# Order alone: z ahead of squares, residual ahead of z's split, and an MLP pair between two state sums

## The chip, the cores and the metric

The kernel runs on the 8 cores of one Trainium2 chip. Each core takes 2 of the 16 batch rows and works alone; no core waits for another. The metric is the device time of one execution in microseconds (us), that of the slowest core. Engines are named as in the profile: PE multiplies matrices, DVE and ACT are the vector and scalar engines, POOL and SP issue most transfers here.

## What is computed

The reference normalises x over its 256 channels and adds two branches to x. One is a time mix with a recurrent state per head (16 heads of 16), the other an MLP of 256 to 1024 to 256 with dequantised weights. Cut to what matters:

```
xn  = layernorm(x);  xx = shifted(xn) - xn
m   = tanh((xn + xx*maa_x) @ w1) @ w2            # five mixes: w, k, v, r, g
x_f = xn + xx*(maa_f + m_f)
r, k, v = x_r @ W_r, x_k @ W_k, x_v @ W_v;  g = silu(x_g @ W_g)
w   = decay + tanh(x_w @ dw1) @ dw2
y_t = r_t . (S + u * k_t v_t);   S = S * exp(-exp(w_t)) + k_t v_t      # along T = 512
att = (group_norm(y) * gamma + beta) * g @ W_o
z   = layernorm(xn) * gamma2 + beta2
mlp = xn + 0.5 * (silu(z @ w_fc1 + b1) @ w_fc2 + b2)
out = x + att + mlp
```

Inputs are 16 x 512 x 256 in float32, and so is the output.

## The kernel before

A core's 2 x 512 tokens are cut into four units of 256 tokens (u = 0 to 3; units 0 and 1 are the halves of one batch row). The state is carried in steps of 8 tokens: within a block of 8 the products are made by DVE (inside_first, inside_last), across blocks by one scan (`scan`), and `times_r` (line 1336, four groups for each unit) multiplies the states by r into `z_buf`, which PE sums in `sum_y` (line 638).

Each engine has one queue, written out by hand as a list of calls in its block: PE from line 718, ACT from line 1012, DVE from line 1397. In the loop over s the engines do the second half of unit s (state, MLP), the first half of unit n = s + 1 (mixes, projections) and the last part of unit q = s - 1 (group norm, output). Semaphores tie the queues together; within a queue the order is as written.

The results of PE lie in a ring of 7 PSUM banks. `tiles()` (line 62) lists all 124 tiles in the order in which PE fills them; tile number i takes bank i modulo 7, so that PE may fill it only when tile i - 7 has been read (`bank_free`, line 235). A reader is known by a running count over ACT or over DVE, so ACT and DVE have to read their tiles in the order of the list too.

The calls that matter here:
- `mixes(n)` on PE (line 506): eight products into four banks, after waiting for all four banks; then ACT's `mix` (line 879) takes them out, two activations for each, and DVE's `scale_mix` (line 1213) multiplies them by xx. POOL then adds xnT to each by an accumulating transfer (line 444).
- `mlp_in(u, f)` on PE (line 615): a pair of hidden slices, twelve matmuls at line 474, from hT_hi and hT_lo; ACT's `mlp_silu` (line 987) takes it out.
- `z_turn(n)` on PE transposes the normalised tokens, ACT's `z(n)` (line 857) writes hT and hT_hi in four activations, DVE's `split_z(n)` (line 1153) writes hT_lo = hT - hT_hi.
- `rises(u)` on PE (line 597): 128 small matmuls from `vx` (four ACT copies, line 935) and `kt_sb` into four banks; ACT's `odd_rises` and DVE's `even_rises` take them out ahead of the scan.
- `inside_first(u)` on DVE (line 1260) reads the three score tiles: sc0 at lines 1270 and 1271, sc1 at line 1274, sc2 at line 1277.
- `residual(q)` on DVE (line 1175) adds the second bias (line 1182), for q = 0 an early output too (line 1189), and releases SP's store of the unit; `squares(s)` on ACT (line 965) squares y for `group_var` on PE.

Ahead of the loop, PE's list for the end of unit 0 reads

```
keys_by_token(1)
values_by_token(1)
sum_y(0, 2)
sum_y(0, GROUPS - 1)
```

and each pass of the loop begins with `mixes(n)`, then `mlp_in(s, 0)`, then `rises(s)`.

Of the kernel before, what the change touches and what calls it, by code (L numbers as in the profile page):

```python
# [52 lines left out]
MIXES = ["mv", "mw", "mk", "mr"]  # L53
FCS = [f"fc{f}" for f in range(0, FT, 2)]
# [3 lines left out]
RISES = [f"rise{r}" for r in range(STRIPES)]  # L58
# [3 lines left out]
def tiles():  # L62

    def of(u, *names):
        return [(name, u) for name in names]

    last = UNITS - 1
    order = of(0, "xn", "w1", *MIXES, "v") + of(1, "xn") + of(0, "td", "mg", "dw", "k", "r")
    order += of(1, "w1") + of(0, "g") + of(1, *MIXES) + of(2, "xn") + of(0, *SCORES, "kt", "vt", "z")
    order += of(1, "v", "td") + of(0, *RISES) + of(1, "k", "mg", "dw", "r")  # L70
    order += of(0, FCS[0]) + of(1, "g") + of(0, *FCS[1:3]) + of(2, "w1") + of(0, FCS[3]) + of(1, "z") + of(0, EARLY[0]) + of(1, *SCORES) + of(1, "kt", "vt")
    for s in range(1, last):
        n, q = s + 1, s - 1
        if s > 1:
            order += of(s, "kt", "vt")
        order += of(n, *MIXES) + of(s, FCS[0], *RISES, FCS[1]) + of(q, "var") + of(s, FCS[2])
        if n < last:
            order += of(n + 1, "xn")
        order += of(s, FCS[3])
        if q == 0:  # L80
            order += of(q, EARLY[1])
        order += of(n, "v", "td", "k") + of(q, "rstd") + of(n, "mg", "dw", "r") + of(q, *OUTS) + of(n, "g", "z")
        if n < last:
            order += of(n + 1, "w1")
        order += of(n, *SCORES)
    s, q = last, last - 1
    order += of(s, "kt", "vt", FCS[0]) + of(q, "var") + of(s, *RISES, *FCS[1:]) + of(q, "rstd")
    return order + of(q, *OUTS) + of(s, "var", "rstd")
# [23 lines left out]
def time_mix_and_mlp(nc, x, vectors, time_maa_w1, time_maa_w2, decay_w1, decay_w2, w_proj, w_o,  # L112
                     fc1_q, fc1_s, fc2_q, fc2_s, fc2_b, out):
    ctx = ExitStack()
    with ctx:
# [352 lines left out]
        def _(pe):  # L468
# [8 lines left out]
            def half(a):  # L477
                return slice(a * TU, (a + 1) * TU)
# [136 lines left out]
            def mlp_in(u, f):  # L615

                if f == 0:
                    pe.wait_ge(z_split, u + 1)
                    if u == 0:
                        pe.wait_ge(fc_ready, 1)  # L620
                fill(f"fc{f}", u, [p for k in range(2) for p in sum_of(half(k), [
                    (w[:, c, (f + k) * P:(f + k + 1) * P], h[:, c]) for c in range(CT)
                    for w, h in ((fc1_hi, hT_hi), (fc1_hi, hT_lo), (fc1_lo, hT_hi))])])

            def sum_y(u, g):

                pe.wait_ge(z_done, u * GROUPS + g + 1)
                if g == 0:
                    need(pe, y_ready, u)
                    if u == 0:  # L630
                        pe.wait_ge(gathers_ready, 1)
                z = z_of(u, g)
                for lo in range(2):
                    k = 2 * (g % 2) + lo
                    for a in range(CT):
                        for i in range(2):
                            rows = slice((a * 2 + i) * TM, (a * 2 + i + 1) * TM)
                            last = nc.tensor.matmul(y_ps[rows, g // 2], gather[:, k], z[:, i * 2 + lo, a],  # L638
                                                    start=(k == 0), stop=(k == STRIPES - 1))
                last.then_inc(ysum_done, 1)  # L640
# [118 lines left out]
            keys_by_token(1)  # L759
            values_by_token(1)  # L760
            sum_y(0, 2)
            sum_y(0, GROUPS - 1)
            for s in range(1, UNITS - 1):
                n, q = s + 1, s - 1
                if s > 1:
                    keys_by_token(s)
                    values_by_token(s)
                mixes(n)
                mlp_in(s, 0)
                rises(s)  # L770
                mlp_in(s, 2)
                group_var(q)
                mlp_in(s, 4)
                if n + 1 < UNITS:
                    xn_turn(n + 1)
                mlp_in(s, 6)
                if q == 0:
                    early_mlp(1)
                project(n, V_, "v")
                decay_rank(n)  # L780
                sum_y(s, 0)
                project(n, K_, "k")
                group_rstd(q)
                decay_out(n)
                sum_y(s, 1)
                project(n, R_, "r")
                sum_y(s, 2)
                output(q, 0)
                sum_y(s, 3)
                output(q, 1)  # L790
                project(n, G_, "g")
                z_turn(n)
                if n + 1 < UNITS:
                    rank(n + 1)
                scores(n)
# [26 lines left out]
        def _(act):  # L822
# [106 lines left out]
            def values_by_token(u):  # L929

                filled("vt", u)
                if u == 0:
                    act.wait_ge(masks_ready, 1)
                for i in range(HERE):
                    last = activation(vx[:, i].rearrange("p t c -> p (t c)"), bank("vt", u), ACT.Copy,  # L935
                                      scale=here[:, i:i + 1])
                last.then_inc(act_drained, 1)
# [16 lines left out]
            def gates(n):  # L954
                filled("g", n)
                if n >= len(g_sb):
                    act.wait_ge(yg_ready, n + 1 - len(g_sb))
                activation(g_sb[n % len(g_sb)][:, :, :], pair("g", n), ACT.Silu).then_inc(act_drained, 1)  # L958
# [28 lines left out]
            def mlp_silu(u, f):  # L987
                filled(f"fc{f}", u)
                if u == 0 and f == 0:
                    act.wait_ge(fc_ready, 1)  # L990
                if u >= 2 and f == 0:
                    act.wait_ge(tile_filled, after(OUTS[-1], u - 2))
                for k in range(2):
                    last = activation(y1[u % 2][:, f + k], pair(f"fc{f}", u)[:, k], ACT.Silu,  # L994
                                      bias=vec[:, FC1B + f + k:FC1B + f + k + 1])
                last.then_inc(act_drained, 1)
# [65 lines left out]
            for s in range(1, UNITS - 1):  # L1062
                n, q = s + 1, s - 1
                keys_by_token(s)
                values_by_token(s)
                for f in MIX_ORDER[:-1]:
                    mix(n, f)
                if s == 1:
                    squares(q)
                mlp_silu(s, 0)  # L1070
                odd_rises(s)
                grows(s)
                mlp_silu(s, 2)
                mlp_silu(s, 4)
                if n + 1 < UNITS:
                    xn(n + 1)
                mlp_silu(s, 6)
                deviation(q)
                activation(warm[:], one[:, 0:1], ACT.Tanh)
                if q == 0:  # L1080
                    early_mlp(1)
                values(n)
                decay_rank(n)
                keys(n)
                mix(n, G_)
                decays(n)
                receptances(n)
                if n + 2 < UNITS:
                    normalise(n + 2)
                second_norm(n)  # L1090
                residual(q)
                gates(n)
                squares(s)
                z(n)
                if n + 1 < UNITS:
                    rank(n + 1)
            u = UNITS - 1
# [17 lines left out]
        def _(dve):  # L1115
# [334 lines left out]
            inside_last(0)  # L1450
            levels(1)
            times_r(0, 2)
            times_r(0, GROUPS - 1)
            split_z(1)
            carry_over(1)
            for s in range(1, UNITS - 1):
                n, q = s + 1, s - 1
                inside_first(s)
                if s == 1:
                    y_out(q)  # L1460
                inside_last(s)
                for f in MIX_ORDER[:-1]:
                    scale_mix(n, f)
                even_rises(s)
                inverse(q)
                scan(s)
                for g in range(GROUPS):
                    times_r(s, g)
                group_norm(q)
                gate(q)  # L1470
                scale_mix(n, G_)
                carry_over(s + 1)
                if n + 1 < UNITS:
                    shift(n + 1)
                    mix_rank(n + 1)
                levels(n)
                y_out(s)
                add_out(q)
                split_z(n)
                residual(q)  # L1480
            u = UNITS - 1
            q = u - 1
            inside_first(u)
# [67 lines left out]
```

## Time and profile before

| what | value |
|---|---|
| median of 3 runs | 186.9 us (186.69 to 187.31) |
| profiled execution, its own time | 185.75 us |
| its span, slowest core (core 0) | 183.9 us |
| spans of the 8 cores | 181.7 to 183.9 us |
| busy share of the span: PE, DVE, ACT, POOL | 90%, 83%, 62%, 19% |

The span runs from the first to the last instruction of a core; the execution's own time has what lies around it too. A row of a timeline gives the start in us from the span's start, the length in us, the engine, the line, the operation, what it writes and reads, and in brackets the idle time of the engine just before it with what ended it. A row that ends in xN stands for N instructions of one kind, merged. In the page's row of the granted clock each of 40 digits is a slice of the span, in tenths of full speed.

### The profile page before, as it was taken

Reading aid. Unit: us, or ns where it says so; the run is one execution under the profiler, and the core shown is the slowest. Engines: PE = TensorE matmul, PEld = TensorE weight load, DVE = VectorE, ACT = ScalarE, POOL = GpSimd, SP = SyncE. Lnnn points to the kernel's source line nnn. Section 1 sums busy time; section 2 is a strip of 40 time slices with the busy share of each in tenths; the row PEclk is TensorE's granted clock in tenths of the full one; section 3 lists DMA queues with packets and bytes.
Section 4 is the critical chain, followed back from the end, with each engine's and each line's share of the span. In section 5 each row is a group of like instructions: output and inputs, shape, how many; then the busy total and the mean of one; then the engine's idle time right before and its main releaser. Section 6 shows DMA issues by size and latency. Waiting matters only on the chain.

```text
span 183.9 us, 4036 instructions; the slowest of 8 cores (181.7 to 183.9 us)
## 1 busy us (share of the span) xinstructions
PE 165.3 (90%) x1602; PEld 126.6 (69%) x1602; DVE 153.5 (83%) x263; ACT 114.8 (62%) x233; POOL 34.3 (19%) x67
## 2 busy tenths in 40 slices
PE   7669896979898967999999859999999979999993
PEld 6446682657877635997667548966778779966782
DVE  3399999999999999999989596999991299995542
ACT  3329689989975564987484857888810868930100
POOL 2649693230000000640020006400200000000000
PEclk9999999999999999999999966999999996999999
DMA  5899991080000000391030013910040010000011
GB/s 102 242 261 276 280 346 56 4 114 7 0 0 0 0 4 0 46 160 29 0 57 6 2 57 46 161 28 0 0 61 0 0 61 0 4 0 0 5 57 57
DMA packets 9523, 11.62 MB, mean 63 GB/s; under 512 B 960, under 2 KB 8992, under 8 KB 9248
## 3 DMA queue, kind: packets, MB, share of 16 engines
q1 hardware_dynamic: 6240, 8.21, 15.2%
q0 software_dynamic: 3264, 3.15, 12.0%
q8 instruction: 13, 0.21, 0.5%
q14 instruction: 6, 0.05, 0.1%
HBM read 7.16 MB, written 1.05 MB: 45 GB/s over the span
## 4 chain that ended last, share of the span: by engine, by line
PE 55%; DVE 15%; issue 3%; ACT 2%; DVEq 0%; ACTq 0%
PE ring L474 19%; PE ring L669 14%; PE y_ps L638 6%; DVE z_buf L1336 5%; PE ring L677 4%; PE ring L610 3%; PE ring L514 2%; PE ring L651 1%; DVE start L1326 1%; DVE fc_sb L1173 1%; PE ring L569 1%; PE ring L540 1%; PE ring L527 1%; ACT vx L935 1%; PE ring L490 1%
## 5 line engine op out<-in xcount | busy, mean ns | idle before, releaser
L1336 DVE TENSOR_TENSOR z_buf<-start,rk 128x2048 f32<-128x2048 f32 x16 | 35.9, 2286 | 0.1
L444 POOL DMA_DIRECT2D mixed<-xnT x12 | 14.9, 1763 | 88.8 <-DVE mixed L1213 88.8
L669 PE MATMUL ring<-fc_sb,y 128*128 128x256 f32 x128 | 29.7, 383 | 0.6 <-ACT y L994 0.6
L669 PEld LDWEIGHTS ring<-fc_sb,y 128*128 128x128 f32 x128 | 23.6, 190 | 5.3 <-issue 1.2
L879 ACT ACTIVATE mixed<-ring,vec 128x256 f32<-128x256 f32 x40 | 15.6, 490 | 8.2 <-PE ring L514 7.0
L474 PE MATMUL ring<-hT_hi,fc_hi 128*128 128x256 f32 x64 | 20.6, 322 | 0.0
L474 PE MATMUL ring<-hT_lo,fc_hi 128*128 128x256 f32 x64 | 19.1, 298 | 0.0
L474 PE MATMUL ring<-hT_hi,fc_lo 128*128 128x256 f32 x64 | 19.0, 297 | 0.0
L638 PE MATMUL y_ps<-z_buf,gather 128*32 128x256 f32 x256 | 16.9, 385 | 1.4 <-DVE z_buf L1336 1.4
L994 ACT ACTIVATE y<-ring,vec 128x256 f32<-128x256 f32 x32 | 13.5, 486 | 5.6 <-PE ring L474 5.5
L474 PEld LDWEIGHTS ring<-hT_hi,fc_hi 128*128 128x128 f32 x64 | 13.1, 205 | 2.7 <-issue 2.2
L1213 DVE TENSOR_TENSOR mixed<-mixed,xx 128x512 f32<-128x512 f32 x20 | 13.2, 687 | 0.6 <-ACT mixed L879 0.6
L474 PEld LDWEIGHTS ring<-hT_lo,fc_hi 128*128 128x128 f32 x64 | 13.2, 207 | 0.1
L474 PEld LDWEIGHTS ring<-hT_hi,fc_lo 128*128 128x128 f32 x64 | 13.1, 205 | 0.0
L638 PEld LDWEIGHTS y_ps<-z_buf,gather 128*32 128x32 f32 x256 | 6.8, 109 | 9.1 <-DVE z_buf L1336 3.2
L935 ACT ACTIVATE vx<-ring,here 128x512 f32<-128x512 f32 x16 | 9.8, 708 | 0.9 <-PE ring L593 0.9
L569 PE MATMUL ring<-e,head_ones 128*64 128x256 f32 (+2 forms) x64 | 9.0, 414 | 1.5 <-DVE e L1250 1.5
L1317 DVE SCALAR_TENSOR_TENSOR start<-ring,parity,start 128x128 f32<-128x128 f32 x32 | 8.6, 342 | 1.8 <-ACT start L951 1.8
L610 PE MATMUL ring<-vx,kt_sb 32*32 32x128 f32 x512 | 8.3, 304 | 1.8 <-ACT y L994 1.0
L514 PE MATMUL ring<-m_sb,w_sb 32*128 32x256 f32 x64 | 5.5, 466 | 4.4 <-DVE p L1274 3.9
L1326 DVE TENSOR_TENSOR_SCAN start<-grow,start 128x1056 f32<-128x1056 f32 x4 | 9.3, 2326 | 0.2
L958 ACT ACTIVATE g_sb<-ring 128x512 f32<-128x512 f32 x4 | 2.4, 597 | 10.9 <-PE ring L474 10.9
(151 smaller groups left out, 362.0 us busy)
## 6 DMA issues: line engine op xcount, KB each, us to landing
mixed<-xnT POOLq DMA_DIRECT2D x12, 256.0 KB, 5.1
y<-fc_q SPq DMA_DIRECT2D x1, 1024.0 KB, 11.5
y<-fc_s SPq DMA_DIRECT2D x1, 1024.0 KB, 15.8
fc_sb<-fc_q SPq DMA_DIRECT2D x1, 1024.0 KB, 15.5
sc<-fc_s SPq DMA_DIRECT2D x1, 1024.0 KB, 13.9
out<-resid SPq DMA_DIRECT2D x3, 256.0 KB, 2.1
x_sb<-x SPq DMA_DIRECT2D x2, 256.0 KB, 3.7
x_sb<-x SPq DMA_DIRECT2D x1, 512.0 KB, 9.5
```

Source lines behind the costliest of these rows:

```text
L444: nc.gpsimd.dma_start(mixed[f][:, :, :], xnT[:, :, tok(n, 1)], accum_op=ALU.add).then_inc(mix_added[f], 16)
L474: last = nc.tensor.matmul(ring[0:rows, AT[name, u] % RING, part], w, m, start=start, stop=stop)
L569: last = nc.tensor.matmul(ring[rows, AT[name, n] % RING, at:at + width], head_ones[:], e[:, a], start=True, stop=True)
L610: last = nc.tensor.matmul(to, kt_sb[tokens, t, keys], vx[tokens, :, t, keys], start=True, stop=True)
L638: last = nc.tensor.matmul(y_ps[rows, g // 2], gather[:, k], z[:, i * 2 + lo, a], start=(k == 0), stop=(k == STRIPES - 1))
L669: last = nc.tensor.matmul(out, y1[q % 2][:, f, t * P:(t + 1) * P], fc2_sb[:, f], start=(f == 0), stop=(alone and f == FT - 1))
L879: last = activation(mixed[f][:, a], pair(TILE_OF[f], n)[:, a], ACT.Identity, bias=vec[:, k:k + 1])
L935: last = activation(vx[:, i].rearrange("p t c -> p (t c)"), bank("vt", u), ACT.Copy, scale=here[:, i:i + 1])
L994: last = activation(y1[u % 2][:, f + k], pair(f"fc{f}", u)[:, k], ACT.Silu, bias=vec[:, FC1B + f + k:FC1B + f + k + 1])
L1213: tt(m, m, xx[n % 2][:, :, :], ALU.mult).then_inc(mix_scaled, 1)
L1326: nc.vector.tensor_tensor_scan(s, grow[:, :, :].rearrange("p l i -> p (l i)"), s, 0.0, ALU.mult, ALU.add).then_inc(scan_done, 1)
L1336: tt(z_of(u, g)[:, :, :, :], start[:, g * lanes:(g + 1) * lanes, 0:BLOCKS].unsqueeze(3).to_broadcast([P, lanes, BLOCKS, STEP]), rk[u % 2][ ...
```

## The change

It changes only the order of calls, in four lists that have to agree.

1. In unit 1's stage the first MLP pair `mlp_in(1, 0)` moves on PE from behind `mixes(2)` to between `sum_y(0, 2)` and `sum_y(0, 3)`. In `tiles()` the tile fc0 of unit 1 therefore stands ahead of the four mix tiles of unit 2, ACT's `mlp_silu(1, 0)` stands ahead of its mixes, and DVE's `split_z(1)` stands ahead of the last `times_r` of unit 0.
2. In each pass of the loop (s = 1 and 2) ACT does `z(n)` ahead of `squares(s)`.
3. In each pass DVE does `residual(q)` ahead of `split_z(n)`.

No instruction is added or removed, and no tile changes its size.

```diff
--- before.py
+++ after.py
@@ -71,9 +71,11 @@
     order += of(0, FCS[0]) + of(1, "g") + of(0, *FCS[1:3]) + of(2, "w1") + of(0, FCS[3]) + of(1, "z") + of(0, EARLY[0]) + of(1, *SCORES) + of(1, "kt", "vt")
     for s in range(1, last):
         n, q = s + 1, s - 1
-        if s > 1:
-            order += of(s, "kt", "vt")
-        order += of(n, *MIXES) + of(s, FCS[0], *RISES, FCS[1]) + of(q, "var") + of(s, FCS[2])
+        if s == 1:
+            order += of(s, FCS[0]) + of(n, *MIXES)
+        else:
+            order += of(s, "kt", "vt") + of(n, *MIXES) + of(s, FCS[0])
+        order += of(s, *RISES, FCS[1]) + of(q, "var") + of(s, FCS[2])
         if n < last:
             order += of(n + 1, "xn")
         order += of(s, FCS[3])
@@ -759,6 +761,7 @@
             keys_by_token(1)
             values_by_token(1)
             sum_y(0, 2)
+            mlp_in(1, 0)
             sum_y(0, GROUPS - 1)
             for s in range(1, UNITS - 1):
                 n, q = s + 1, s - 1
@@ -766,7 +769,8 @@
                     keys_by_token(s)
                     values_by_token(s)
                 mixes(n)
-                mlp_in(s, 0)
+                if s > 1:
+                    mlp_in(s, 0)
                 rises(s)
                 mlp_in(s, 2)
                 group_var(q)
@@ -1063,11 +1067,14 @@
                 n, q = s + 1, s - 1
                 keys_by_token(s)
                 values_by_token(s)
+                if s == 1:
+                    mlp_silu(s, 0)
                 for f in MIX_ORDER[:-1]:
                     mix(n, f)
                 if s == 1:
                     squares(q)
-                mlp_silu(s, 0)
+                else:
+                    mlp_silu(s, 0)
                 odd_rises(s)
                 grows(s)
                 mlp_silu(s, 2)
@@ -1090,8 +1097,8 @@
                 second_norm(n)
                 residual(q)
                 gates(n)
+                z(n)
                 squares(s)
-                z(n)
                 if n + 1 < UNITS:
                     rank(n + 1)
             u = UNITS - 1
@@ -1450,8 +1457,8 @@
             inside_last(0)
             levels(1)
             times_r(0, 2)
+            split_z(1)
             times_r(0, GROUPS - 1)
-            split_z(1)
             carry_over(1)
             for s in range(1, UNITS - 1):
                 n, q = s + 1, s - 1
@@ -1476,8 +1483,8 @@
                 levels(n)
                 y_out(s)
                 add_out(q)
+                residual(q)
                 split_z(n)
-                residual(q)
             u = UNITS - 1
             q = u - 1
             inside_first(u)
```

## Rows read from the trace of the kernel before

**Rows 1.** Cores: us from first to last instruction, mean granted clock.
```profile
core 0: 183.9 us, clock 0.972
...
core 1: 181.7 us, clock 0.991
...
core 4: 182.8 us, clock 0.991
```

**Rows 2.** Page, parts 2 and 4: granted clock; chain that ended last.
```profile
PEclk9999999999999999999999966999999996999999
...
PE 55%; DVE 15%; issue 3%; ACT 2%; DVEq 0%; ACTq 0%
```

**Rows 3.** The chain by time, core 0: start us, us, what.
```profile
70.36 1.15 PE ring L514 x16
...
71.50 1.67 PE ring L474 x12
```

**Rows 4.** Timeline, core 1, DVE, unit 1's stage: start, us, what [idle].
```profile
64.33 4.49 DVE L1336 TENSOR_TENSOR z_buf<-start,rk 128x2048 f32<-128x2048 f32 x2
...
68.74 0.69 DVE L1158 TENSOR_TENSOR hT_lo<-hT,hT_hi 128x512 fp32r<-128x512 f32 x1
...
70.97 1.21 DVE L1277 TENSOR_TENSOR p<-ring,v_sb 128x1024 f32<-128x1024 f32 x1
```

**Rows 5.** Timeline, core 1, PE, the same stretch.
```profile
68.88 1.07 PE L638 MATMUL y_ps<-z_buf,gather 128*32 128x256 f32 x16 [1.13 <-DVE z_buf L1336]
...
71.20 1.15 PE L514 MATMUL ring<-m_sb,w_sb 32*128 32x256 f32 x16 [1.25 <-DVE p L1274]
...
74.05 1.89 PE L610 MATMUL ring<-vx,kt_sb 32*32 32x128 f32 x128
```

**Rows 6.** Timeline, core 1, ACT, the same stretch.
```profile
72.33 3.03 ACT L879 ACTIVATE mixed<-ring,vec 128x256 f32<-128x256 f32 x8 [3.50 <-PE ring L514]
```

**Rows 7.** Timeline, core 1, ACT, boundary to unit 2.
```profile
100.98 0.60 ACT L958 ACTIVATE g_sb<-ring 128x512 f32<-128x512 f32 x1 [1.99 <-PE ring L474]
...
102.28 0.63 ACT L965 ACTIVATE y_sq<-y_sb 128x512 f32<-128x512 f32 x1 [0.71 <-PE ring L474]
...
105.85 2.42 ACT L935 ACTIVATE vx<-ring,here 128x512 f32<-128x512 f32 x4 [0.30 <-PE ring L593]
...
109.59 3.02 ACT L879 ACTIVATE mixed<-ring,vec 128x256 f32<-128x256 f32 x8 [1.32 <-PE ring L514]
```

**Rows 8.** Timeline, core 1, DVE, boundary to unit 2.
```profile
95.76 0.69 DVE L1228 TENSOR_TENSOR e<-e,rk 128x512 f32<-128x512 f32 x1 [0.47 <-ACT rk L920]
...
104.77 0.69 DVE L1158 TENSOR_TENSOR hT_lo<-hT,hT_hi 128x512 fp32r<-128x512 f32 x1 [1.91 <-ACT hT_hi L865]
...
106.70 0.68 DVE L1270 TENSOR_TENSOR y_sb<-ring,v_sb 128x512 f32<-128x512 f32 x1
```

**Rows 9.** Timeline, core 1, PE, boundary to unit 2.
```profile
108.46 1.15 PE L514 MATMUL ring<-m_sb,w_sb 32*128 32x256 f32 x16 [2.65 <-DVE p L1274]
...
111.31 1.89 PE L610 MATMUL ring<-vx,kt_sb 32*32 32x128 f32 x128
...
121.47 1.07 PE L638 MATMUL y_ps<-z_buf,gather 128*32 128x256 f32 x16
```

**Rows 10.** Timeline, core 1, DVE, boundary to unit 3.
```profile
144.43 0.69 DVE L1158 TENSOR_TENSOR hT_lo<-hT,hT_hi 128x512 fp32r<-128x512 f32 x1 [4.27 <-ACT hT_hi L865]
...
147.17 1.21 DVE L1277 TENSOR_TENSOR p<-ring,v_sb 128x1024 f32<-128x1024 f32 x1
```

**Rows 11.** Timeline, core 1, ACT, boundary to unit 3.
```profile
145.47 2.42 ACT L935 ACTIVATE vx<-ring,here 128x512 f32<-128x512 f32 x4 [0.30 <-PE ring L593]
```

**Rows 12.** Timeline, core 1, PE, unit 3's stage.
```profile
148.64 1.89 PE L610 MATMUL ring<-vx,kt_sb 32*32 32x128 f32 x128 [0.97 <-ACT y L994]
...
160.35 1.07 PE L638 MATMUL y_ps<-z_buf,gather 128*32 128x256 f32 x16 [0.38 <-DVE z_buf L1336]
```

**Rows 13.** Windows, core 4: busy PE, PEld, DVE, ACT, POOL; clock, DMA.
```profile
70.00:75.00 5.00, 4.01 (x28) 3.30 (x28) 4.97 (x11) 1.93 (x6) 0.00 (x0) 0.66 0.00 0
```

## The prediction

> **What bounds the kernel now.** First the spans of the cores [rows 1]: 183.9 us on the slowest, 181.7 us on core 1, which shows that one program takes 2.2 us more or less on cores that do the same work. The granted clock of the page [rows 2] says where: core 0 has full clock but for the slices from 105.7 to 114.9 us and from 151.7 to 156.3 us (a slice is 183.9 / 40 = 4.6 us). Core 1 was 0.84 us behind core 0 at the mixes of unit 2 (71.20 us [rows 5] against 70.36 us [rows 3]) and still ended 2.2 us ahead of it, so core 0's falls of the clock cost it about 3.0 us. I work the order out on core 1, whose stages run undisturbed, and put the clock on top.
>
> Then the chain that ended last [rows 2]: 55% of the span PE, 15% DVE, 3% issue. PE is the spine, and what can be won are the places where it sits idle: in unit 1's stage 1.13 us ahead of the last state sum and 1.25 us ahead of mixes(2) [rows 5], at the next boundary 2.65 us ahead of mixes(3) [rows 9], in the last stage 0.97 us ahead of rises(3) and 0.38 us ahead of a state sum [rows 12]. The releaser named at both mixes is DVE's line 1274, the second of inside_first's products. DVE itself idled ahead of split_z(2) for 1.91 us [rows 8] and ahead of split_z(3) for 4.27 us [rows 10], each time for z on ACT. So the loop at a boundary is: PE ends z_turn, ACT does squares and then z, DVE does split_z, then residual, then inside_first, and PE's mixes wait for its banks.
>
> **Part 1, the early MLP pair in unit 1 (PE, DVE and ACT orders).** On DVE split_z(1) (0.69 us) goes ahead of the last times_r. Before, two times_r run 64.33 to 68.82 us and split_z stands behind them at 68.74 us [rows 4]. After, the first ends near 66.6 us, the split near 67.2 us, the second near 69.4 us. The sum on DVE is the same; carry_over now stands right behind the times_r it waits for and may lose some 0.1 us. The pair on PE is twelve matmuls of 1.67 us together [rows 3]. It starts behind sum_y(0,2), near 67.75 us, ends near 69.4 us, and fills the hole of 1.13 us [rows 5]; sum_y(0,3) moves from 68.88 to about 69.5 us, which nobody feels, since y_out reads it after 72.18 us.
>
> The catch is the ring of PSUM banks. One tile more ahead of the mixes shifts them by a bank: mr(2) now takes the bank of sc2, not of sc1. So mixes(2) wait for line 1277, which runs 70.97 to 72.18 us [rows 4], not for the product ahead of it that ended by 71.05 us. With the same 0.15 us from DVE's end to PE's start and the 0.1 us of carry_over they start near 72.4 us, not 71.20: 1.2 us later. Behind them ACT's mix starts 1.13 us after mixes' start (71.20 to 72.33 us [rows 5, 6]), and rises(1) waited for the second mix, mw. After, its last bank is mv's, the first mix, so one pair of activations (3.03 / 4 = 0.76 us [rows 6]) drops out of the wait. Rises(1) thus moves by 1.2 - 0.7 = +0.5 us, from 74.05 to about 74.55 us. The pair that left the queue gives nothing back: its place is now idle time, about 70.6 to 72.4 us and 73.5 to 74.5 us. Behind rises(1) PE had no idle time to the end of the stage, so the 0.5 us stays. DVE's own work here is late by the 0.1 us alone: ACT's mixes come 1.2 us later, but the pair's silu has left ACT's queue behind them, and DVE has four scale_mix to do before it needs ACT's odd rises. Bounds for this part: 0 (if the bank wait costs nothing) to +1.2 us (if the dropped mix gives nothing); I take +0.5.
>
> A rule of the Trainium skill speaks against this part. What the rows show: core 4 ran the stretch from 70 to 75 us at a granted clock of 0.66 [rows 13], right behind these idle times; its mean over the span is 0.991 [rows 1]. The Trainium skill (TensorE: Matmul & The Clock Gate, What's actually happening) says that the throttled clock is the default and that activity releases it. By that rule more idle time in one place should make such falls commoner here; with a fall on the core that ends last the span would be 181.4 us, without one 180.1 us (both worked out below). Core 4 shows the price: 0.34 x 5 = 1.7 us of full-clock work at most, and it ended 1.1 us behind core 1 [rows 1].
>
> **Part 2, z(2) ahead of squares(1), residual(0) ahead of split_z(2).** ACT was done with gates(2) at 100.98 + 0.60 us, stood 0.71 us for y until 102.28 us, did squares in 0.63 us and only then z [rows 7], which was through when split_z started at 104.77 us [rows 8]. After, 0.71 + 0.63 = 1.34 us leave z's path, and PE's z_turn comes 0.5 us late: z ends 0.84 us earlier, near 103.9 us. The squares follow and are needed by var(1), which stands behind rises(2) on PE. DVE: levels(2) waited 0.47 us for ACT's rk [rows 8], which follows PE, so DVE is 0.5 us late up to the end of add_out(0), near 103.4 us (before, 104.77 - 1.91 = 102.86 us). Now residual(0)'s two additions (between split_z's end 105.46 and 106.70 us, so 1.24 us, plus 0.1 us since they now stand directly behind what they wait for) fill the wait for z, then comes split_z, and inside_first(2) starts near 105.4 us, not 106.70 [rows 8]: 1.3 us earlier. Their store on SP's queue, which by then holds nothing but stores, leaves about as much earlier; the accumulating transfers of mixed(3) follow DVE's scale_mix, also 1.3 us earlier, PE only about 1 us earlier, so they are not late. Mixes(3) go from 108.46 to about 107.15 us. But ACT's mix(3) may not start before the four vx copies of unit 2 are through: 105.85 + 2.42 us [rows 7], and 0.5 us late with PE, so 108.77 us; it started at 109.59 us. That is the new late one: 0.82 us are left of 1.3. Rises(2) moves from 111.31 to about 110.5 us [rows 9]. The pair fc0(2) follows mixes(3) at once and is through before that. DVE keeps its 1.3 us, so z_buf is there for sum_y(2,0), at 121.47 us before [rows 9], and PE comes 0.82 us earlier to it. Bounds: 0.1 us (if part 1 costs 1.2, all of which delays vx) to 1.3 us (if it costs nothing).
>
> **The same order at the last boundary.** ACT's squares(2) leaves z's path (0.5 us), DVE's residual(1) fills a wait of 4.27 us [rows 10] and leaves the path too (0.6 us), so line 1277 of unit 3 ends at 147.3 us instead of 148.38 us in the old frame. PE has kept running through scores and the copies, so mixes are no matter here; rises(3) started at 148.64 us behind 1277 [rows 10, 12]. The next late thing is vx, done at 145.47 + 2.42 = 147.89 us [rows 11]. So between 0.2 and 0.5 us are won; I take 0.4. DVE, 1.1 us earlier or as early as the odd rises allow, then no longer holds sum_y(3,1): another 0.38 us [rows 12]. Together 0.78, taken as 0.75 us; bounds 0.2 and 1.1.
>
> **The sum on an undisturbed core:** 0.82 + 0.75 = 1.6 us, bounds 0.3 and 2.4 us: core 1 from 181.7 to 180.1 us, and core 0, 0.84 us ahead, to 179.3 us had it no fall of the clock.
>
> **The clock.** Core 0's two falls followed PE's idle times of 2.65 and 0.97 us, which become about 0.9 + 0.5 us and some 0.6 us. I expect those falls mostly gone, and a fall in unit 1's stage instead on some cores at 1.1 to 1.7 us, as on core 4. The slowest core is then about 180.1 + 1.3 = 181.4 us, 2.5 us less than 183.9. The profiled execution took 185.75 us, 1.85 us around its span; after, 183.25 us. The median of the three runs shown is 186.9 us, 1.15 us above the profiled one, probably from cores with more falls; I carry the difference over: 184.4 us.
>
> **Rivals.**
> The clock as before: falls of 3.0 us stay on the slowest core, at other places. Only 1.6 us are won: 185.3 us. For it: falls differ from core to core for the same program. Against: the largest idle time shrinks by two thirds. Chance 0.20.
> No fall at all on the slowest core: 3.0 + 1.6 - 0.84 (a late starter such as core 1 sets the end) = 3.8 us, 183.1 us. Against: part 1 gathers idle time. Chance 0.10.
> The change doesn't do what it says: the pair fills one hole and makes a larger one, part 1 costs 1.2 us, and the rest wins 0.1 + 0.2 = 0.3 us: 186.6 us, no measurable difference. Chance 0.10.
> Slower: the clock falls in unit 1's stage by the full price of core 0's first fall (3.0 us less some 0.7 for its second, 2.3 us), on a core that keeps both of its later falls: 2.3 - 1.6 = +0.7 us, 187.6 us. The place is mixes(2) to rises(1); it decides from the point where the falls add up instead of replacing one another, above 1.6 us. By the rule of the Trainium skill above it could happen. Chance 0.08.
> The forecast, 184.4 us, has 0.52; its own range is 183.5 to 185.1 us.
>
> **How the numbers follow.** A change under 0.3% (0.56 us) can't be told from none here. Faster takes the forecast, the first and the second rival: 0.82; same 0.10; slower 0.08. The range 182.9 to 186.1 us holds those three cases with the spread of the sum's bounds and leaves the last two out.
>
> **What would show it.** Right: on a core with full clock rises(1) about 0.5 us later against the last state sums; mixes(2) released by line 1277; no DVE wait ahead of split_z(2) worth naming, residual ahead of it; idle time ahead of mixes(3) under 1.2 us; ACT going from vx straight into mix(3); rises(3) released by vx. Wrong: a wait ahead of mixes(3) still above 2 us, rises(1) later by 1 us or more, or spans of full-clock cores that stay at 181.7 us.

## The result, and the profile after

The changed kernel takes 186.0 us (185.47 to 186.12), the kernel before 187.06 us beside it (186.69 to 187.31). The ratio is 0.9938, with an interval of 0.9917 to 0.9959: faster by 0.6%, some 1.1 us, where 2.5 us were forecast. The time lies in the wide range and outside the forecast's own (183.5 to 185.1 us). Slow executions, of some 200 us with a much lower mean clock on some cores, are left out of all ranges and ratios here and below (one of six of each kernel here, though the two medians are of all six). The gain is small against what the kernel before does by itself: on the four chips of the experiments below it took 184.5 to 187.8 us, as its falls of the clock differ from execution to execution. The profiled execution took 186.08 us. The spans of its cores, with the granted clock of each:

```profile
core 0: 184.3 us, clock 0.962
...
core 2: 181.4 us, clock 0.981
...
core 4: 181.1 us, clock 0.981
```

Against [rows 1] the slowest core hasn't moved (183.9 us), and seven of the eight cores have lost clock (core 6 stays at 0.981): apart from core 0 the lowest mean before was 0.981, which is the best one here. In other executions of the changed kernel a single core now and then kept the full clock, and its span was 178.9 to 179.1 us. So the order won something, and the clock took a good part of it back. The page's row of the granted clock for core 0 shows where:

```profile
PEclk9996999999999999657999999999999999999999
```

The digits 6 of before, from 105.7 to 114.9 us and from 151.7 to 156.3 us [rows 2], are gone, as predicted. Three slices from 73.7 to 87.5 us have taken their place (a slice is 184.3 / 40 = 4.6 us), and one near 16 us. By windows, first core 2, a typical one (length, busy PE, PEld, DVE, ACT, POOL, then clock, DMA share, GB/s):

```profile
70.00:75.00 5.00, 2.42 (x83) 1.92 (x84) 4.97 (x11) 2.25 (x7) 0.00 (x0) 0.81 0.00 0
75.00:80.00 5.00, 5.00 (x97) 4.54 (x77) 4.04 (x12) 4.42 (x11) 4.63 (x4) 0.50 0.66 95
80.00:85.00 5.00, 5.00 (x39) 4.87 (x39) 4.37 (x4) 2.62 (x7) 0.27 (x1) 1.00 0.84 121
105.00:115.00 10.00, 8.74 (x189) 6.82 (x186) 9.80 (x20) 8.93 (x23) 1.85 (x3) 1.00 0.09 30
145.00:155.00 10.00, 9.72 (x195) 9.30 (x195) 9.71 (x22) 8.46 (x18) 0.00 (x0) 1.00 0.02 3
```

and core 0, the slowest, in the same stage:

```profile
75.00:80.00 5.00, 5.00 (x139) 4.38 (x139) 4.87 (x14) 4.88 (x12) 3.49 (x4) 0.50 0.39 56
80.00:85.00 5.00, 5.00 (x25) 5.00 (x25) 3.10 (x6) 1.12 (x4) 1.41 (x2) 0.50 1.09 157
```

A clock of 0.50 is the lower level, 1.2 of 2.4 GHz, and PE is busy throughout at it: this is work done at half the clock. All eight cores fall here, to between 0.50 and 0.64 in the window from 75 to 80 us. Before, two did (0.66 from 70 to 75 us, as in [rows 13]), and both were at full clock again from 75 us on. What PE did ahead of it, on core 2 (start, us, what, in brackets the idle time before and its releaser):

```profile
68.64 1.07 PE L640 MATMUL y_ps<-z_buf,gather 128*32 128x256 f32 x16
71.61 1.15 PE L516 MATMUL ring<-m_sb,w_sb 32*128 32x256 f32 x16 [1.91 <-DVE p L1284]
73.73 2.81 PE L612 MATMUL ring<-vx,kt_sb 32*32 32x128 f32 x128 [0.97 <-ACT mixed L883]
...
102.95 0.60 PE L492 MATMUL ring<-ident,z_tok 128*128 128x128 f32 x4
...
108.86 1.15 PE L516 MATMUL ring<-m_sb,w_sb 32*128 32x256 f32 x16 [0.87 <-DVE p L1281]
```

(L516 are mixes, L612 rises, L640 sum_y, L492 z_turn, L1281 and L1284 the products on sc1 and sc2, which were L1274 and L1277.) The two idle times of 1.13 and 1.25 us, which had 1.07 us of a state sum between them [rows 5], have become one of 1.91 us, released by the product on sc2, and one of 0.97 us between mixes and rises. The mixes still run in 1.15 us. The rises, 1.89 us before [rows 5], take 2.81 us: the clock fell between the two. At the next boundary the idle time ahead of mixes(3) has shrunk from 2.65 [rows 9] to 0.87 us.

The loop at that boundary, ACT and DVE on core 2:

```profile
104.99 0.58 ACT L869 ACTIVATE hT_hi<-ring,vec 128x256 fp32r<-128x256 f32 x1
105.44 0.65 ACT L969 ACTIVATE y_sq<-y_sb 128x512 f32<-128x512 f32 x1
...
108.02 2.42 ACT L939 ACTIVATE vx<-ring,here 128x512 f32<-128x512 f32 x4 [0.30 <-PE ring L595]
110.32 3.04 ACT L883 ACTIVATE mixed<-ring,vec 128x256 f32<-128x256 f32 x8
```

```profile
105.89 0.69 DVE L1196 TENSOR_TENSOR resid<-resid,early_sb 128x512 f32<-128x512 f32 x1
106.49 0.69 DVE L1165 TENSOR_TENSOR hT_lo<-hT,hT_hi 128x512 fp32r<-128x512 f32 x1
107.10 0.69 DVE L1277 TENSOR_TENSOR y_sb<-ring,v_sb 128x512 f32<-128x512 f32 x1
```

ACT's z (its last activation at 104.99 us) now runs ahead of the squares. The 1.91 us of waiting ahead of split_z [rows 8] are gone, residual stands in their place, and ACT goes from vx straight into the mixes of unit 3 without the 1.32 us of [rows 7]. This is the loop that the prediction drew. What isn't is the clock.

### The profile page after: what moved, and what is told of

It is laid out like the page before. It is cut to its first block and busy times, and to the rows that moved or that the text cites. A ratio compares the mean times of both kernels' runs of the same rounds, so it can differ in the third digit from the quotient of the medians.

```text
span 184.3 us, 4036 instructions; the slowest of 8 cores (181.1 to 184.3 us)
## 1 busy us (share of the span) xinstructions
PE 168.0 (91%) x1602; PEld 128.5 (70%) x1602; DVE 153.9 (84%) x263; ACT 114.6 (62%) x233; POOL 34.6 (19%) x67
## 5 line engine op out<-in xcount | busy, mean ns | idle before, releaser
L640 PE MATMUL y_ps<-z_buf,gather 128*32 128x256 f32 x256 | 17.1, 385 | 0.6 <-DVE z_buf L1343 0.5
L640 PEld LDWEIGHTS y_ps<-z_buf,gather 128*32 128x32 f32 x256 | 6.7, 109 | 8.3 <-issue 3.2
L718 PE MATMUL y_ps<-early_sb 128*128 128x256 f32 x26 | 10.1, 558 | 1.2 <-DVE early_sb L1404 1.2
L612 PE MATMUL ring<-vx,kt_sb 32*32 32x128 f32 x512 | 8.5, 312 | 2.3 <-ACT mixed L883 1.4
L718 PEld LDWEIGHTS y_ps<-early_sb 128*128 128x128 f32 x26 | 7.2, 290 | 3.3 <-DVE early_sb L1404 1.2
L612 PEld LDWEIGHTS ring<-vx,kt_sb 32*32 32x32 f32 x512 | 6.8, 111 | 3.8 <-ACT mixed L883 1.9
```

The source lines that it names most:

```text
L612: last = nc.tensor.matmul(to, kt_sb[tokens, t, keys], vx[tokens, :, t, keys], start=True, stop=True)
L718: nc.tensor.matmul(out, idle[:, 0:P], idle[:, :], start=True, stop=True)
```

## Experiments

Two theories stood at the start. The first: the order wins about what was forecast, and the early pair of part 1 gives it back by making the clock fall in unit 1's stage. The rival: the order itself wins less, because part 1's later rises or a new late one at the boundaries cost more than I took. Filling TensorE's idle times tells them apart: a kernel whose clock doesn't fall shows the price of its order alone.

**1. Each half alone.** `part2` is the kernel before with the loop's two swaps only; `part1` has only the early pair and split_z(1) ahead of the last times_r.

```diff
# part2, against before
-                squares(s)
                 z(n)
+                squares(s)
...
+                residual(q)
                 split_z(n)
-                residual(q)
# part1, against before (the lists of tiles and of ACT to match)
             sum_y(0, 2)
+            mlp_in(1, 0)
             sum_y(0, GROUPS - 1)
...
                 mixes(n)
-                mlp_in(s, 0)
+                if s > 1:
+                    mlp_in(s, 0)
...
             times_r(0, 2)
+            split_z(1)
             times_r(0, GROUPS - 1)
-            split_z(1)
```

> Only the loop's two swaps (z ahead of squares, residual ahead of split_z); unit 1's MLP pair, its tile, its silu and split_z(1) stay where they were before. Theory 'idle time of part 1 brings the clock down': unit 1's stage has its old, smaller idle times, so falls of the clock there are as rare as before (some cores, 1 to 1.7 us), the falls near 108 us are gone, and the order wins 0.5 us more than in the changed kernel (2.1 us). Time 183.8 to 184.9 us, clearly below the changed kernel's. Rival 'the falls belong to the run and not to part 1': falls at 70 to 80 us on most cores as in the changed kernel, 185.3 to 186.3 us. Rival 'part 1 carries the gain': 186.5 to 187.3 us, as before.

> Only the MLP pair of unit 1 with its tile, silu and split_z(1); the loop's two swaps are undone. Theory 'idle time of part 1': falls at 70 to 80 us on nearly all cores, rises(1) 0.5 us later by order, and nothing won later: 187.5 to 189.5 us, slower than before. Rival 'falls belong to the run': 0.5 us later alone, 187.3 to 187.7 us. Rival 'the pair fills a hole and wins': 185.5 to 186.5 us.

Measured: part2 183.19 us (181.21 to 183.73), ratio 0.979 (0.974 to 0.985); part1 188.33 us (187.75 to 189.96), ratio 1.011 (1.006 to 1.015), slower than before. Part2 is 0.6 us below the range of its first theory, part1 inside that of its own. Part2, core 4, which kept its clock, by windows and on PE:

```profile
70.00:75.00 5.00, 4.25 (x142) 3.66 (x149) 4.97 (x10) 3.17 (x9) 0.00 (x0) 1.00 0.00 0
```

```profile
70.70 1.15 PE L514 MATMUL ring<-m_sb,w_sb 32*128 32x256 f32 x16 [1.25 <-DVE p L1274]
...
106.20 1.15 PE L514 MATMUL ring<-m_sb,w_sb 32*128 32x256 f32 x16 [0.87 <-DVE p L1274]
```

Part1, core 4, the same two views:

```profile
75.00:80.00 5.00, 5.00 (x91) 4.56 (x78) 3.96 (x11) 4.44 (x10) 4.71 (x4) 0.50 0.67 98
110.00:115.00 5.00, 4.39 (x44) 3.64 (x60) 4.96 (x10) 2.84 (x8) 0.10 (x1) 0.66 0.13 46
```

```profile
71.54 1.15 PE L516 MATMUL ring<-m_sb,w_sb 32*128 32x256 f32 x16 [1.90 <-DVE p L1284]
...
110.61 2.04 PE L516 MATMUL ring<-m_sb,w_sb 32*128 32x256 f32 x16 [2.65 <-DVE p L1281]
```

The swaps alone make the idle time ahead of mixes(3) 0.87 us and leave unit 1's stage as it was; the clock fell there on three of eight cores. The pair alone makes 1.90 us out of 1.25 ahead of mixes(2) and leaves the 2.65 us: the clock fell in both places, in each on seven of eight cores (at 110 us the mixes take 2.04 us instead of 1.15). So the pair is what costs, and the changed kernel is slower than its better half by 2.8 us.

**2. The changed kernel, and part2, with the idle times filled.** Matmuls that nothing reads, into the bank that PE is about to fill; no order changes.

```diff
+            def busy(name, u, count):
+                drained(pe, EARLY[0], 0)
+                bank_free(pe, AT[name, u])
+                for _ in range(count):
+                    nc.tensor.matmul(bank(name, u)[:, 0:P], idle[:, 0:P], idle[:, 0:P], start=True, stop=True)
...
             sum_y(0, GROUPS - 1)
+            busy(MIXES[0], 2, 8)
...
                 mixes(n)
                 if s > 1:
                     mlp_in(s, 0)
+                else:
+                    busy(RISES[0], s, 4)
                 rises(s)
# part2_busy, against part2
             sum_y(0, 2)
+            busy(MIXES[0], 2, 4)
             sum_y(0, GROUPS - 1)
+            busy(MIXES[0], 2, 5)
...
+                    busy(MIXES[0], n, 3)
                 mixes(n)
                 mlp_in(s, 0)
+                if s > 1:
+                    busy(RISES[0], s, 2)
                 rises(s)
...
+            busy(RISES[0], u, 1)
             rises(u)
```

> The changed kernel, with matmuls whose results nobody reads in the two idle times of unit 1's stage: 8 of 128 columns ahead of mixes(2), 4 ahead of rises(1), into the banks that are filled next. No wait is taken away and the order is the same. Theory 'idle time brings the clock down': granted clock 1.0 from 70 to 85 us on all cores, spans 178.9 to 180.3 us, time 181.5 to 182.7 us. Rival 'the falls come from something else (load of the other cores, the row-tiled matmuls)': falls at 70 to 80 us as in the changed kernel, 185.5 to 187 us, the added matmuls at half clock delaying the mixes by up to 1.6 us more.

> The loop's two swaps alone, with unread matmuls of 128 columns in each idle time: 4 ahead of sum_y(0,3), 5 ahead of mixes(2), 3 ahead of mixes(3), 2 ahead of rises(2), 1 ahead of rises(3). Theory 'idle time brings the clock down': clock 1.0 behind the start on all cores, and 0.5 us less than the changed kernel with filled idle times: 181.0 to 182.2 us. Rival 'the falls come from something else': 184 to 186 us, as the swaps alone.

Measured: after_busy 181.81 us (181.64 to 182.1), ratio 0.975 (0.971 to 0.978); part2_busy 181.56 us (181.5 to 181.92), ratio 0.974 (0.971 to 0.977). After_busy, core 5, windows and PE (L725 are the added matmuls):

```profile
70.00:75.00 5.00, 5.00 (x142) 4.30 (x140) 4.97 (x11) 2.31 (x7) 0.00 (x0) 1.00 0.01 3
75.00:80.00 5.00, 5.00 (x85) 4.80 (x65) 4.97 (x14) 4.84 (x12) 4.73 (x4) 1.00 0.67 97
```

```profile
69.54 2.05 PE L725 MATMUL ring<-early_sb 128*128 128x128 f32 x16
71.52 1.15 PE L516 MATMUL ring<-m_sb,w_sb 32*128 32x256 f32 x16
...
73.69 1.90 PE L612 MATMUL ring<-vx,kt_sb 32*32 32x128 f32 x128
...
100.44 0.60 PE L492 MATMUL ring<-ident,z_tok 128*128 128x128 f32 x4
...
109.55 1.89 PE L612 MATMUL ring<-vx,kt_sb 32*32 32x128 f32 x128 [0.41 <-ACT mixed L893]
...
145.99 1.90 PE L612 MATMUL ring<-vx,kt_sb 32*32 32x128 f32 x128 [0.28 <-ACT vx L949]
```

(The row says x16 where the kernel has eight: each is shown as two.) Mixes(2) start when they did, no earlier, and rises(1) too; only the clock stays at 1.00, on all cores from 70 to 85 us. That is worth 186.0 - 181.81 = 4.2 us. The stage's length from mixes(2) to z_turn(2) is 100.44 - 71.52 = 28.9 us here; on core 2 of the changed kernel it was 102.95 - 71.61 = 31.3 us, on core 0 (72.76 and 105.84 us) 33.1 us. A fall costs 2.4 us on one and 4.2 us on the other; on the six cores not named here the stage took 31.1 to 31.4 us, a cost of 2.2 to 2.5 us.

Between the two filled kernels only 181.81 - 181.56 = 0.25 us remain, and the ranges overlap. That isn't the pair's own price, since part2_busy has a new wait in the same stage on some cores, ahead of the projection for g, for POOL's accumulating transfer (core 0):

```profile
98.78 1.99 PE L474 MATMUL ring<-mixed,wg_sb 128*128 128x256 f32 x8 [0.41 <-DMA mixed<-xnT]
```

From sum_y(0,2) to z_turn(2) a core without a fall takes 34.1 us in part2 and 34.7 to 34.8 us in after_busy1 below, and from z_turn(2) to the end both take 78.4 to 78.6 us. The shortest spans in any execution say the same, 178.2 and 178.8 us. So the pair itself costs 0.5 to 0.6 us, as predicted.

**3. Which idle time it is.** `after_busy1` fills only the one ahead of mixes(2), `after_busy2` only the one ahead of rises(1), `after_part` puts three matmuls ahead of mixes(2).

```diff
# after_busy1, against after
+            busy(MIXES[0], 2, 8)
# after_busy2, against after, ahead of rises(1)
+                    busy(RISES[0], s, 4)
# after_part, against after
+            busy(MIXES[0], 2, 3)
```

> The changed kernel with only the first idle time of unit 1's stage filled (8 matmuls ahead of mixes(2)); the 0.95 us ahead of rises(1) stay idle. Theory 'the falls come from the two idle times close to each other': one of 0.95 us alone is no worse than those that part 2 leaves, so no falls or few: 181.7 to 183 us. Rival 'any idle time right ahead of rises brings a fall': falls at 75 to 80 us on most cores, 184.5 to 186 us.

> The changed kernel with TensorE's idle time ahead of rises(1) alone (0.97 us in the changed kernel) filled by four matmuls that nothing reads; the 1.9 us ahead of mixes(2) stay idle. First theory, the long idle time decides by itself: the clock still falls in unit 1's stage on most cores, and the time stays within 0.5 us of the changed kernel's 186.0 us. Rival, the fall needs both idle times close to each other: no fall between 70 and 85 us on at least six of eight cores, and a time near 182 us, as when the first alone is filled (181.82 us).

> The changed kernel with three matmuls that nothing reads behind sum_y(0,3), so that TensorE's idle time ahead of mixes(2) shrinks from 1.9 us to some 1.5 us (eight of them took 2.05 us but overlap what follows; three are worth some 0.4 us); the idle time ahead of rises(1) stays. First theory, a fall becomes rarer step by step with the length of the idle time: falls on some cores between 70 and 85 us, a time between 182.5 and 185.5 us. Rival, any work that breaks the idle time up prevents the fall: no fall, near 182 us. Third, this little changes nothing: falls on all cores, 185.5 to 186.5 us.

Measured: after_busy1 181.82 us (181.65 to 182.07), after_busy2 183.27 us (182.78 to 183.65), after_part 185.33 us as the median of all its ten executions (181.86 to 185.95; in seven of them one to three cores took 183.2 to 184.2 us, 11 of all 80). PE ahead of the stage: after_busy2, core 6, and after_part, core 5:

```profile
72.64 2.09 PE L516 MATMUL ring<-m_sb,w_sb 32*128 32x256 f32 x16 [1.90 <-DVE p L1293]
```

```profile
70.13 0.94 PE L725 MATMUL ring<-early_sb 128*128 128x128 f32 x6
72.10 1.15 PE L516 MATMUL ring<-m_sb,w_sb 32*128 32x256 f32 x16 [1.04 <-DVE p L1292]
74.22 2.81 PE L612 MATMUL ring<-vx,kt_sb 32*32 32x128 f32 x128 [0.97 <-ACT mixed L891]
```

Put together, by the idle times ahead of mixes(2) and of rises(1) and the cores of the profiled execution that fell between 70 and 85 us:

| kernel | idle ahead of mixes(2), rises(1) | cores that fell | their spans, us | spans of the others |
|---|---|---|---|---|
| changed | 1.91, 0.97 | 8 of 8 | 181.1 to 184.3 | none |
| after_busy2 | 1.90, 0 | 4 of 8 | 180.4 to 181.9 | 178.9 to 179.5 |
| after_part | 1.04, 0.97 | 2 of 8 | 183.6, 183.6 | 178.8 to 179.8 |
| after_busy1 | 0, 1.00 | 0 of 8 | none | 178.9 to 179.9 |

Both theories of after_busy2 miss: the long idle time alone is enough for a fall on half of the cores, not on most and not on none. In after_part falls have become rarer, as its first theory had it, but not cheaper. The spans hold falls in the first 20 us too, so the price is read from the stage: from sum_y(0,2) to z_turn(2) the cores without a fall take 34.6 to 34.8 us in these kernels, the four of after_busy2 36.1 to 36.3 us, both of after_part 38.8 us, and of the changed kernel seven 36.9 to 37.2 us and core 0 38.9 us. A fall thus costs 1.4 to 1.6 us in after_busy2, and 4.2 us on both cores of after_part, as much as on core 0 of the changed kernel. And since the time is that of the slowest of eight cores, two dear falls cost nearly what eight do: filling half of an idle time won 0.7 us, filling it whole 4.2.

**4. What the falls cost before.** The order of before with its idle times filled; `before_busy` with 24 narrow matmuls (4 and 5 around sum_y(0,3), 11 ahead of mixes(3), 4 ahead of rises(3)), `before_wide` with 11 of double width (2 and 2, 5 and 2).

```diff
# before_wide, in busy()
-                    nc.tensor.matmul(bank(name, u)[:, 0:P], idle[:, 0:P], idle[:, 0:P], start=True, stop=True)
+                    nc.tensor.matmul(bank(name, u)[:, 0:C], idle[:, 0:P], idle[:, :], start=True, stop=True)
```

> The kernel before, order untouched, with unread matmuls of 128 columns in its idle times: 4 ahead of sum_y(0,3), 5 ahead of mixes(2), 11 ahead of mixes(3), 4 ahead of rises(3). Theory 'clock and order are two separate terms': no fall of the clock behind the start, spans of cores with full clock 180.9 us, with the fall at the start 181.7 us; time 183.3 to 184.2 us, some 1.5 to 2.4 us above the swaps with filled idle times (181.56 us). Rival 'the order gains nothing by itself, all of the gain is clock': 181.5 to 182.2 us, as the swaps with filled idle times.

> The kernel before again with its idle times filled, with fewer and wider unread matmuls (256 columns: 2 ahead of sum_y(0,3), 2 ahead of mixes(2), 5 ahead of mixes(3), 2 ahead of rises(3)), since the 24 narrow ones brought a wait of 1.5 us inside rises(3) that nothing released ('issue'). Theory 'that wait comes with the number of added instructions, and order alone is worth some 2 us': no such wait, cores with full clock at 180.6 to 181.2 us, time 183.0 to 184.0 us. Rival 'the wait belongs to this order': it comes again, 185.5 to 187 us. Rival 'order is worth nothing': 181.5 to 182.2 us.

Measured: before_busy 186.72 us (186.18 to 188.04), ratio 1.000 (0.997 to 1.003); before_wide 183.73 us (183.53 to 183.83), ratio 0.984 (0.980 to 0.988). The first lies above both of its theories (183.3 to 184.2 and 181.5 to 182.2 us) and decides nothing, since it has a wait of its own inside the rises of unit 3, which are cut after 124 of 128 matmuls; on core 5:

```profile
147.96 1.86 PE L610 MATMUL ring<-vx,kt_sb 32*32 32x128 f32 x124
151.28 0.41 PE L610 MATMUL ring<-vx,kt_sb 32*32 32x128 f32 x4 [1.46 <-issue]
```

"Issue" is time in which PE waited for nothing that the profile shows. All eight cores have this wait, of 1.24 to 2.06 us, and on three of them the clock fell behind it. With fewer added instructions before_wide has none. Its cores with full clock take 180.9 to 181.2 us. Before's falls thus cost 186.91 (the kernel before on the same chip) - 183.73 = 3.2 us, and the order of the change is worth 183.73 - 181.81 = 1.9 us. Cores that kept the full clock say so without any added matmul: 180.7 to 181.3 us in the executions of the kernel before, 178.9 to 179.1 us in those of the changed one. This ends the rival theory: the order won more than I forecast.

**5. Each swap alone.** `z_busy` has only z ahead of squares, `resid_busy` only residual ahead of split_z; both have 4 and 5 filling matmuls around sum_y(0,3), 5 ahead of mixes(3), 2 ahead of rises(2) and 2 ahead of rises(3).

```diff
# z_busy, against before
-                squares(s)
                 z(n)
+                squares(s)
# resid_busy, against before
+                residual(q)
                 split_z(n)
-                residual(q)
```

> Only z ahead of squares on ACT, idle times filled (4 and 5 in unit 1, 5 ahead of mixes(3), 2 ahead of rises(2), 2 ahead of rises(3)). Theory 'each swap alone reaches the cap that vx sets': z ends 1.34 us earlier and mixes(3) with it, ACT's mix(3) can win 1.32 us at most; at the last boundary 0.4 us and the state sum's 0.38 us less: 181.5 to 182.2 us, within 0.4 us of both swaps. Rival 'the two swaps add up': half of the gain, 182.3 to 183.0 us.

> Only residual ahead of split_z on DVE, idle times filled as in the run before. Theory 'each swap alone reaches the cap that vx sets': 1.24 us of residual leave DVE's path at unit 2's boundary, 0.6 us at the last: 181.5 to 182.2 us, within 0.4 us of both swaps. Rival 'the two swaps add up': 182.3 to 183.0 us.

Measured: z_busy 182.25 us as the median of four executions (181.93 to 182.54), ratio 0.975 (0.972 to 0.978); resid_busy 181.91 us (181.68 to 182.36), ratio 0.973 (0.970 to 0.976). ACT at the boundary, core 5 of z_busy and then core 5 of resid_busy:

```profile
105.32 2.42 ACT L948 ACTIVATE vx<-ring,here 128x512 f32<-128x512 f32 x4 [0.29 <-PE ring L593]
107.74 3.03 ACT L892 ACTIVATE mixed<-ring,vec 128x256 f32<-128x256 f32 x8
```

```profile
105.08 2.42 ACT L948 ACTIVATE vx<-ring,here 128x512 f32<-128x512 f32 x4 [0.30 <-PE ring L593]
107.51 3.03 ACT L892 ACTIVATE mixed<-ring,vec 128x256 f32<-128x256 f32 x8
```

Either swap alone brings ACT's mixes up against vx, and the kernels reach 182.3 and 181.9 us where both swaps reach 181.56 us. Against 183.73 us of before_wide that is 1.5, 1.8 and 2.2 us: the gains don't add, since vx caps them, as the prediction said of the two together. How near one swap comes to both isn't shown. Resid_busy lies in the range of its first theory and z_busy between the ranges of its two, and the added matmuls cost both something: on core 5 rises(2) stand directly behind them, 9.5 us after z_turn(2) where part2 has 9.1 us, and "issue" waits of 0.2 to 0.8 us follow rises(3) on all cores of z_busy and six of resid_busy.

**6. The best of it.** `part2_start` is part2 with 2 and 2 wide matmuls around sum_y(0,3) and with the two runs of unread matmuls that the kernel already has at its start lengthened.

```diff
-            keep_clock(y_ps[:, 0], 6)
+            keep_clock(y_ps[:, 0], 8)
...
-            keep_clock(y_ps[:, 0], 3)
+            keep_clock(y_ps[:, 0], 5)
...
             sum_y(0, 2)
+            busy(MIXES[0], 2, 2)
             sum_y(0, GROUPS - 1)
+            busy(MIXES[0], 2, 2)
```

> The loop's two swaps, unit 1's two idle times filled with 2 and 2 unread matmuls of 256 columns, and the two runs of idle matmuls at the kernel's start made longer (8 for 6 and 5 for 3), to take the fall at 8 to 13 us away. Theory: no fall on any core, spans 178.3 to 179.0 us, 180.5 to 181.3 us. Rival 'the start is bound by the loads and its fall costs nothing, or the longer runs delay the first products': 181.5 to 182.3 us, as the swaps with filled idle times.

Measured: 181.11 us, ratio 0.969 (0.965 to 0.973). The page's head and its row of the clock:

```profile
span 179.0 us, 4070 instructions; the slowest of 8 cores (178.5 to 179.0 us)
...
PEclk9999999999999999999999999999999999999999
```

No core falls anywhere, and the cores end within 0.5 us of each other. It beats the kernel before by 3.1% and the changed one by 186.0 - 181.11 = 4.9 us, nearly all of it clock.

## Why the prediction missed

The step that failed is in the part on the clock: "I expect those falls mostly gone, and a fall in unit 1's stage instead on some cores at 1.1 to 1.7 us, as on core 4." The later falls did go. The new one came on all eight cores, not some, at 2.2 to 2.5 us on seven of them and 4.2 us on core 0, the slowest. I had taken its size from a fall that followed idle times of 1.13 and 1.25 us and was over by 75 us [rows 13], though my own part 1 said that these would become about 1.8 and 1.0 us; and I set a middling core as the slowest where the slowest of eight is the one with the dearest fall. The rule of the Trainium skill that the prediction weighed (TensorE: Matmul & The Clock Gate, What's actually happening), that the throttled clock is the default and activity releases it, agrees with these runs: with PE busy in the idle time the clock stayed at 1.00 on eight of eight cores, with 1.91 and 0.97 us idle it fell on eight of eight. It spoke against part 1, and I gave it 1.3 us of weight on the slowest core.

In the sum: forecast -1.6 us for the order and -0.9 us for the clock, -2.5. Measured by the filled kernels, -1.9 us for the order and 4.2 - 3.2 = +1.0 us for the clock, -0.9, against 1.1 us measured directly. The clock term missed by 1.9 us and by its sign, and the order term was 0.3 us short.

The order's steps, on cores with full clock from here on (core 1 of before, core 5 of after_busy), as starts relative to sum_y(0,2), which began at 66.67 and 65.74 us:

| start of | before | after_busy | moved by | predicted |
|---|---|---|---|---|
| mixes(2) | 4.53 | 5.78 | +1.25 | +1.2 |
| rises(1) | 7.38 | 7.95 | +0.57 | +0.5 |
| mixes(3) | 41.79 | 40.60 | -1.19 | -1.3 |
| rises(2) | 44.64 | 43.81 | -0.83 | -0.82 |
| sum_y(2,0) | 54.80 | 53.77 | -1.03 | -0.82 |
| rises(3) | 81.97 | 80.25 | -1.72 | -1.2 |
| end of span | 115.03 | 113.16 | -1.87 | -1.6 |

- Part 1: the bank of sc2 as releaser, +1.2 us for the mixes and +0.5 us for the rises all hold, and the 0.5 us stay to the end of the stage (34.7 us against 34.1 us).
- Part 2: held, down to vx as the cap of rises(2). DVE's lead gave 0.2 us more at sum_y(2,0) than I carried.
- Last boundary: rises(3), released by vx as predicted, won 1.72 - 1.03 = 0.69 us there instead of 0.4, and the 0.38 us of idle time ahead of the state sum shrank to 0.16 us. Together 1.87 - 1.03 = 0.84 us instead of 0.75.
- Rivals: "clock as before" (185.3 us) is as near in time as "the change does nothing" (186.6 us), but the clock was dearer than before. "No fall" is what the filled kernels show. "The change does nothing" is wrong in kind, as 1.9 us were won and 1.0 lost elsewhere. The slower one had the right place, and with 2.3 us the price on seven cores but not the 4.2 us on core 0; its condition, that the later falls stay, is met by part1, which is slower by 1.5 us, and not by the whole change, since part 2 removes the idle time that they follow.

What I can't settle is the length of a fall. The windows show it over by 80 us on core 2 and not by 85 us on core 0, with the same idle times ahead of it; and it cost less after 1.90 us alone (1.4 to 1.6 us) than after 1.04 and 0.97 us (4.2 us). Nor does the sum of the idle times order the kernels: 1.90 us alone felled four cores, 1.04 and 0.97 us two. Filling idle time changes how many cores fall, with order and waits as they were; no run here separates what decides which of them fall, and for how long.

## What to carry to other kernels

Price an order and the clock apart: fill the matrix engine's idle times with matmuls that nothing reads, once in the old order and once in the new, and each term can be read by itself. Check the filled kernels against cores that kept the full clock with nothing added, as the added matmuls can bring waits of their own. Ask of a reordering where it gathers idle time as well as how much it removes; here the same 2.4 us in two pieces around a state sum felled the clock on two or three cores, and 2.9 us with only the mixes between them on seven (part1) or all eight. Where an idle time can't be closed, a few unread matmuls in it can be worth more than the reordering (4.2 us against 1.9 here), as long as they bring no wait like that of before_busy.

## What the runs showed of the hardware that was not expected

- Halving an idle time (1.91 to 1.04 us) made falls of the clock rarer, two cores instead of eight, but not cheaper: 4.2 us each.
- 24 added narrow matmuls brought a wait of 1.24 to 2.06 us on every core, inside the run of 128 matmuls behind the last of them, with nothing in the profile that PE waited for; 18 narrow ones (z_busy, resid_busy) brought 0.2 to 0.8 us just behind that run, and 11 wide ones none. The orders differ too, and what the wait comes from stays open.
- In some kernels whose clock doesn't fall, one to three cores wait 0.3 to 0.5 us in unit 1's stage for POOL's accumulating transfer (cores 0, 1 and 4 of part2_busy, 4 and 6 of part2_start, 1 of after_busy and of before_wide); in after_busy1, whose clock doesn't fall either, none does. Why stays open.
- A fall in the kernel's first 20 us, of which part2_busy still has one on cores 1 and 3 (their spans are 180.1 and 178.9 us, the best core's 178.7 us), goes when the unread matmuls at the start are lengthened: 181.56 us became 181.11 us. The matmuls added in unit 1 differ too, so not all of that need be the start.
